# The first tile table behind chunk seven's variance power, tiles 0 and 1 a stage later, and first-layer weights by an on-chip copy from tile 8 on

**Trace summary.** One profiled execution on the slowest core, in us unless ns is written; L12 is line 12 of the kernel. 1 busy time (PEld: TensorE's weight loads), 2 busy tenths in 40 slices (PEclk: granted clock), 3 DMA queues, 4 the chain that ended last, 5 costly groups with the idle time before them and its releaser, 6 DMA issues.

```text
span 353.7 us, 10486 instructions
## 1 busy us (share of the span) xinstructions
PE 281.5 (80%) x3558; PEld 213.5 (60%) x3565; DVE 197.8 (56%) x550; ACT 195.4 (55%) x422; POOL 197.7 (56%) x286
## 2 busy tenths in 40 slices
PE   3587869989988888888977594887897797989960
PEld 1344455666675665665646453667886586979950
DVE  1823385777779787887797855665244212323220
ACT  1166676587588577676794652422753234645530
POOL 1343162463864864765757547273868555766781
PEclk9999996969989989999999569557999879999995
DMA  6106100100200201201001001263385887787820
GB/s 242 44 24 244 32 3 2 32 2 2 92 3 17 74 0 45 59 0 60 4 2 61 0 9 55 71 187 121 91 252 164 238 232 194 219 233 219 242 73 1
DMA packets 17370, 32.23 MB, mean 91 GB/s; under 512 B 3100, under 2 KB 9248, under 8 KB 17072
## 3 DMA queue, kind: packets, MB, share of 16 engines
q1 hardware_dynamic: 13968, 24.85, 24.0%
q0 software_dynamic: 2784, 6.32, 5.0%
q10 hardware_dynamic: 576, 0.53, 0.4%
HBM read 24.18 MB, written 7.95 MB: 91 GB/s over the span
## 4 chain that ended last, share of the span: by engine, by line
PE 30%; issue 18%; POOL 14%; DMA 13%; DVE 12%; ACT 9%; SPq 1%; POOLq 1%; ACTq 0%; DVEq 0%
DMA out<-ob,id_u 8%; PE so L683 4%; DVE pt L1117 3%; PE d L668 3%; DMA rin<-routed 3%; POOL rs L1270 3%; POOL routed L1339 3%; POOL out L606 3%; ACT kx L918 2%; PE d L705 2%; PE so L695 2%; PE d L723 2%; PE d L734 2%; PE d L836 2%; PE d L400 2%
## 5 line engine op out<-in xcount | busy, mean ns | idle before, releaser
L1339 POOL DMA_INDIRECT routed<-rows,slot x32 | 32.1, 1002 | 34.6 <-issue 22.4
L606 POOL DMA_INDIRECT out<-ob,id_u x39 | 39.0, 999 | 12.8 <-issue 9.6
L668 PE MATMUL d<-ybd,pack_sb 128*128 128x256 f32 x128 | 36.7, 438 | 1.9 <-ACT wb L913 1.1
L668 PEld LDWEIGHTS d<-ybd,pack_sb 128*128 128x128 f32 x128 | 27.2, 220 | 13.4 <-issue 5.5
L908 ACT ACTIVATE pr<-pr 128x512 f32<-128x512 f32 x32 | 19.8, 621 | 24.8 <-DVE pr L1103 24.8
L683 PE MATMUL so<-kx,qt 32*32 32x128 f32 x1024 | 32.5, 289 | 0.0
L1310 POOL TENSOR_TENSOR t<-pr 128x1024 f32<-128x1024 f32 x8 | 19.0, 2377 | 23.4 <-ACT pr L908 23.4
L683 PEld LDWEIGHTS so<-kx,qt 32*32 32x32 f32 x1024 | 25.1, 111 | 5.4 <-issue 4.1
L597 POOL TENSOR_TENSOR res<-rin,w1s 128x128 f32<-128x128 f32 x39 | 17.8, 455 | 17.0 <-DMA out<-ob,id_u 11.6
L400 PE MATMUL d<-xt,w1s 128*128 128x128 f32 x160 | 23.9, 295 | 3.8 <-issue 1.9
L412 PE MATMUL d<-pack_sb,mid 128*128 x160 | 25.1, 305 | 1.9 <-issue 1.7
(11 more groups left out here) (181 smaller groups left out, 649.6 us busy)
## 6 DMA issues: line engine op xcount, KB each, us to landing
w1s<-w SPq DMA_DIRECT2D x39, 322.0 KB, 3.3
rin<-routed SPq DMA_DIRECT2D x39, 128.5 KB
xb<-x_t SPq DMA_DIRECT2D x8, 256.0 KB, 3.1
pack_sb<-pack SPq DMA_DIRECT2D x1, 2048.0 KB, 8.2
pack_sb<-pack SPq DMA_DIRECT2D x1, 1096.0 KB, 5.8
routed<-pad SPq DMA_DIRECT2D x5, 128.5 KB
out<-ob,id_u POOLq DMA_INDIRECT x39
pack_sb<-pack SPq DMA_DIRECT2D x1, 566.5 KB, 7.3
```

The costliest lines, as they stand in the source:

```text
L606: pool.indirect_dma_start(out, bass.IndirectOffsetOnAxis(id_u[u][:, 0:1], 0), ob[u][:, :], None, bounds_check=N_TOK - 1, oob_is_err=False) ...
L668: mm = pe.matmul(dn[MIX_BANK[k]][:, u * 256:(u + 1) * 256], col["mix_w"][:, blk * P:(blk + 1) * P], ybd[:, :, :].rearrange("p o b -> p (o ...
L1339: pool.indirect_dma_start(routed, bass.IndirectOffsetOnAxis(slot[:, g:g + 1], 0), rows[:, g, :], None).then_inc(sem["scattered"], 16)
```

**Timings so far.**

| | us |
|---|---|
| median of 3 runs (356.4 to 358.23) | 356.48 |
| the profiled execution | 355.53 |
| its span, first to last instruction | 353.7 |
| PE busy in the span | 281.5 (80%) |
| POOL busy in the span | 197.7 (56%) |
| DVE busy in the span | 197.8 (56%) |

**Reference program.**

```python
w_bot = jnp.einsum('bg,got->bot', y, weight * mask[None, :, :])
x2 = jnp.einsum('bnt,bot->bno', x, w_bot) + bias
...                                    # layer norm, attention with 16 heads over 32 tokens
x = x + (o @ wo + bo)
hn2 = _layernorm(x, ln2_g, ln2_b).reshape(-1, h)
idx = jnp.argmax(hn2 @ gate_w + gate_b, axis=-1)
mid = jax.nn.relu(jnp.einsum('th,ehf->etf', hn2, w1) + b1[:, None, :])
y = jnp.einsum('etf,efh->eth', mid, w2) + b2[:, None, :]
moe = y[idx, jnp.arange(hn2.shape[0])]
return x + moe
```

**Change tried.** The first table (`table_pool`) leaves the end of m = 5 and stands in m = 6 behind the two instructions of the chunk's variance power (`rstd`). Its pair sums and its packing go apart on DVE: `first_pair` behind the last score subtraction, `first_b` behind the four transposes. PE's `pairs_pe` goes behind the last score block. Tiles 0 and 1 move back: turn(0) in front of the last value groups, hidden(0) and turn(1) behind them, output(0) to the end of m = 6, hidden(1) into m = 7; ACT's and DVE's parts follow. On POOL, in m = 6, the end of the table stood ahead of the power (L1268, L1270):

Behind each addition stands a copy with its register work. The diff, cut to its core:

```diff
+NDMA = 8
 PACK = [
     [("w2", E * F)],
+    [("w1b", E * W1_WIDTH)],
 ]
+        def weights(eng, s):
+            if s < NDMA:
+                wait_turn(eng, "w1_in", s, s % 4, 4)
+            else:
+                wait(eng, "w1_copy", s - NDMA + 1)
...
             for s in range(NT1):
                 load_rows(s)
-                load_w1(s)
+                if s < NDMA:
+                    load_w1(s)
...
             sp.wait_ge(sem["sched2"], SECOND_STEPS)
-            for s in range(NT1, NT1 + 3):
-                load_w1(s)
...
             for s in range(NT1, NT):
                 load_rows(s)
-                if s >= NT1 + 3:
-                    load_w1(s)
...
+            def copy(s):
+                u = s % 4
+                if s == NDMA:
+                    dve.wait_ge(sem["in4"], 16)
+                    dve.wait_ge(sem["sched1"], FIRST_STEPS)
+                if s == NT1:
+                    dve.wait_ge(sem["sched2"], SECOND_STEPS)
+                wait(dve, "mid_mm", s - 3)
+                wait(dve, "relu_a", 3 * (s - 3))
+                wait(dve, "relu_v", s - 3)
+                wait(dve, "res", 2 * (s - 3))
+                dve.tensor_copy(w1s[u][:, :], col["w1b"][:, bass.ds(expert(s) * W1_WIDTH, W1_WIDTH)]).then_inc(sem["w1_copy"], 1)
...
                 finish(s)
+                if NDMA <= s + 3 < NT:
+                    copy(s + 3)
...
+                if isinstance(a, int) and a == NC - 1:
+                    sp.dma_start(pk[4][:, :], packs[4]).then_inc(sem["in4"], 16)
...
                     rstd(rs2, mv2, "rstd2", "ln2", m)
+                    if isinstance(m, int) and m == SNAP:
+                        table_pool(pool)
...
-                if isinstance(m, int) and m == SNAP - 1:
-                    table_pool(pool)
```

More of the change, by code:

```diff
@@ L74, in sb @@
             return ctx.enter_context(nc.sbuf_tensor(name, shape, dt))
-        names = """in0 in1 in2 in3 in8 consts mix_masked setup setup2 split sel bias8_out bias_mm x_in0 x_in1
+        names = """in0 in1 in2 in3 in4 in8 consts mix_masked setup setup2 split sel bias8_out bias_mm x_in0 x_in1
             h_mm hs u_mm u_out uv uvs pow2 guard gv q8 y_mm y_out yb2 x1 ybd wb_mm wb_out
@@ L80, in build @@
             wo_mm xp ln2 rstd2 nmr2 hn2 resid tr2 hn2_t gate_mm pick rank_mm ids slot scattered
-            sched1 sched2 pads rows_in0 rows_in1 rows_in2 rows_in3 w1_in0 w1_in1 w1_in2 w1_in3 t_tr t_xt mid_mm relu_a relu_v out_mm
+            sched1 sched2 pads rows_in0 rows_in1 rows_in2 rows_in3 w1_in0 w1_in1 w1_in2 w1_in3 w1_copy t_tr t_xt mid_mm relu_a relu_v out_mm
             tiles_tr1 tiles_tr2 res fin stored0 stored1 stored2 stored3 held_pe held_dve held_pool""".split()
@@ L386, in hidden @@
             def hidden(s):
-                wait_turn(pe, "w1_in", s, s % 4, 4)
+                weights(pe, s)
                 if s == 0:
@@ L532, in moe_dve @@
         def moe_dve(dve):
+            expert = expert_words(dve)
+            def copy(s):
[10 more added lines that the diff above has]
+                dve.tensor_copy(w1s[u][:, :], col["w1b"][:, bass.ds(expert(s) * W1_WIDTH, W1_WIDTH)]).then_inc(sem["w1_copy"], 1)
             def relu(s):
@@ L592, in residual @@
                 wait(pool, "t_tr", s + 1)
-                wait_turn(pool, "w1_in", s, u, 4)
+                weights(pool, s)
                 wait(pool, "fin", s - 3)
@@ L734, in iteration @@
                     pe.matmul(dn[2][:, :], col["lora_b"], hs[:, :], start=False, stop=True).then_inc(sem["u_mm"], 1)
-                if late(m) and m == NC - 2:
-                    wait(pe, "hn_t", NC)
-                    wait(pe, "y_out", NC)
-                    wait(pe, "sched1", FIRST_PAIR)
-                    pairs_pe(pe, dn[2], "tiles_tr1")
                 if late(m) and m == NC - 1:
+                    hidden(1)
                     turn(2)
@@ L781, in iteration @@
                 if late(m) and m == NC - 2:
-                    turn(0)
+                    wait(pe, "hn_t", NC)
+                    wait(pe, "y_out", NC)
+                    wait(pe, "sched1", FIRST_PAIR)
+                    pairs_pe(pe, dn[2], "tiles_tr1")
                 if a is not None:
@@ L807, in iteration @@
                 if j is not None:
-                    if late(m) and m == NC - 2:
-                        hidden(0)
-                        turn(1)
                     wait(pe, "st", NI * (j + 1))
@@ L847, in iteration @@
                 if late(m) and m == NC - 2:
-                    pe.wait_ge(sem["in3"], 16)
-                    output(0)
+                    turn(0)
                 if j is not None:
                     values(range(2, NG)).then_inc(sem["pv_mm"], 1)
+                    if late(m) and m == NC - 2:
+                        hidden(0)
+                        turn(1)
                 if n is not None:
@@ L883, in iteration @@
                 if late(m) and m == NC - 2:
-                    hidden(1)
+                    pe.wait_ge(sem["in3"], 16)
+                    output(0)
             pe.wait_ge(sem["in0"], 16)
@@ L936, in iteration @@
                 if last:
+                    relu(1)
                     normed(2)
@@ L967, in iteration @@
                     normed(0)
-                    relu(0)
-                    normed(1)
                 if a is not None:
@@ L1018, in iteration @@
                 if isinstance(m, int) and m == NC - 2:
-                    relu(1)
+                    relu(0)
+                    normed(1)
                 if n is not None:
@@ L1132, in iteration @@
                     split_dve(dve)
+                early, last = (isinstance(m, int) and m == k for k in (NC - 2, NC - 1))
                 if m is not None:
@@ L1142, in iteration @@
                                       ALU.mult).then_inc(sem["o_t"], 1)
+                    if last:
+                        finish(0)
                     if a is not None:
@@ L1159, in iteration @@
                     shifted(j, range(0, 1))
-                early, last = (isinstance(m, int) and m == k for k in (NC - 2, NC - 1))
                 if last:
+                    relu(1)
                     finish(1)
@@ L1167, in iteration @@
                                              ALU.mult).then_inc(sem["nmr2"], 1)
-                if early:
-                    first_pair()
                 if last:
@@ L1177, in iteration @@
                     norm(bn, mv, lambda g: dn[0][:, g * P:(g + 1) * P], "ln1", n)
-                if early:
-                    first_b()
                 if j is not None:
@@ L1187, in iteration @@
                     shifted(j, range(3, NI))
+                if early:
+                    first_pair()
                 if j is not None:
@@ L1193, in iteration @@
                     turned(j, 3)
+                if early:
+                    first_b()
                 if last:
@@ L1227, in iteration @@
                     place(m, p)
-                if early:
-                    finish(0)
                 if j is not None:
@@ L1414 @@
     arrays = {f"pack{n}": np.ascontiguousarray(np.concatenate([parts[name] for name, _ in part], axis=1))
-              for n, part in enumerate(PACK)}
+              for n, part in enumerate(PACK[:4])}
     arrays["w1"] = np.ascontiguousarray(np.concatenate([w1, b1, b2], axis=2).transpose(1, 0, 2)).reshape(E * P, W1_WIDTH)
+    arrays["pack4"] = np.ascontiguousarray(arrays["w1"].reshape(E, P, W1_WIDTH).transpose(1, 0, 2)).reshape(P, E * W1_WIDTH)
     arrays["x_t"] = np.ascontiguousarray(a["x"].reshape(N_TOK, H).T)
```

**Estimate beforehand.** Bound: POOL's residuals waiting for stores, slowed mostly by weight loads, and PE's stop before the first table. Gains 2.5 + 1.7 + 6.7 + 2.8, together 13.7 us, gave span 340.0, median 343.0; forecast 340.5 to 346, range 338 to 351.

**Outcome.** Change in run time: -3.2%.

| | before | changed |
|---|---|---|
| median, us | 356.44 (355.62 to 358.23, 4 runs) | 345.14 (343.4 to 347.7, 4 runs) |
| ratio | 1 | 0.9682 [0.9608, 0.9757] |
| profiled execution, us | 355.53 | 347.7 |
| its span, us | 353.7 | 345.9 |

The change gains 11.3 us; 13.7 were forecast. The profiled execution of the changed kernel is the slowest of its four, and its loop runs late before the change has done anything: the scatter of m = 5 starts at 212.74 instead of 210.45. In the fourteen traces of this study it starts between 208.8 and 212.7, in no order that follows the kernels. I therefore count from that scatter wherever two traces are compared at a place ahead of the tiles.

The account below looks back on a forecast made before the run.

Parts of the forecast that it names:

- The table part: Chunk 7's power ahead of the first table: POOL's residual 2 starts 2.5 us earlier; rival that it fails, 0.07.
- The load of 2.6 MB: Weight table loaded once in the loop behind the last x chunk: 10.6 us long, costing nothing.
- Residuals 2 to 9: POOL's residuals of tiles 2 to 9: seven tiles at 1.95 and the scatter, 18.8 us for 20.53.
- Residual 9 to output 10: From POOL's residual of tile 9 to PE's second matmul group of tile 10: no gain or loss counted.
- beside other work, nothing on the path: DVE's 31 weight copies, 0.50 us each: DVE has room and PE reads each a whole tile later.
- Output 10 to 16: PE's second matmul groups of tiles 10 to 16: 11.7 us for 18.37, gaining 6.7.
- store loop: POOL's residual s+2 waits for store s-2 to land; rival: stays 2.2 us a tile, 349.8 us, chance 0.19.
- The border: Between the two tables, outputs of tiles 16 to 17: the same 6.2 us, nothing gained.
- Output 17 to 38: PE's second matmul groups of tiles 17 to 38: 21 x 1.95 = 41.0 us for 43.73, gaining 2.8.
- The collisions: DVE's copies and POOL exclude each other in the tiles: POOL loses 0.05 to 0.1 us per copy.
- the mutual blocking: Rival, tiles 10 to 38: copies and POOL block each other every tile, 2.45 to 2.6 us each; chance 0.09.
- PE alone: Rival in the tiles: PE alone sets the pace, 1.90 us a tile, 339.1 us in all; chance 0.13.

Follow-up runs that it names:

- both traces: Profiles of the changed kernel's first measurement (345.14 us, ratio 0.9682) and of its unchanged repeat on another chip (344.76 us, ratio 0.9699).
- short loads: Changed kernel with the 31 dropped weight loads issued into unread buffers, each only 64 of 644 columns; 348.62 us, ratio 0.9688.
- the loads kept: Changed kernel with the 31 dropped weight loads issued in full, with their old waits, into buffers nobody reads; 354.93 us, ratio 0.9968.
- The run with the reduction: Changed kernel with each weight copy made by a DVE reduction over an axis of one element; 344.58 us, ratio 0.9694.
- the version with the register load moved ahead: Changed kernel plus earlier second-table half, tiles 12 to 16 in the other PSUM bank, chunk eight's slots before the first copy, its register load earlier; 345.32 us.
- the version with the earlier half: Changed kernel with the second table's first half one tile earlier in DVE's row; 343.32 us, ratio 0.9583.
- the weight part alone: Kernel before, with only the first-layer weights from tile 8 on copied by DVE from a table loaded once; 349.59 us, ratio 0.9757.

**Why the prediction was right, and where its steps failed.**

**The table part** was right in kind and size at its own place: 2.5 us were forecast for residual 2, 3.1 came in both traces. The stop of 5.67 us became 1.71, the power follows its variance, PE waited 0.84 us for tile 0's rows. What I had not said is that such a gain has to get through the tiles: alone it ended at a ratio of 0.9985, which these runs can't tell from nothing.

**The load of 2.6 MB** took 10.4 us and cost nothing: the scatters of m = 2 and 3 are 25.5 us apart in both traces. 10.6 were forecast; 8.2 us scaled from 2048 to 2576 KB give 10.3.

**Residuals 2 to 9** took 19.35 us; 18.8 were forecast.

**Residual 9 to output 10** was to stay at 1.56 and took 5.15. This is the largest miss, 3.6 us. The step that failed: "beside other work, nothing on the path". I had priced the copies from a stretch from 320 to 340, where DVE is 30% busy. Between tiles 8 and 11 DVE also works for chunk eight and the second table, and PE's transpose stands behind that table. Ahead of it came four copies of 0.50 to 0.73 us, idle time of 1.11 us in front of the first, and a table half that took 0.87 us longer, for a reason that no run isolates. Of the 2.88 us that PE then waited 1.12 had been there before. The clock, low from 271.8 to 275.2 behind that stop, added to the loss. The cover was missing in one stretch.

**Output 10 to 16** was to take 6 x 1.95 = 11.7 and took 13.19. Two steps failed. One is the pace: I read 1.90 from tiles beyond 17, where the output has a bank of its own, and used it for tiles whose first layer waits for an addition out of the shared bank. In the trace of before this was to be seen, in the same outputs as the earlier trace rows, without an idle time that named it:

```profile
272.68 1.15 PE L412 MATMUL so<-pack_sb,mid 128*128 x8
...
274.96 1.15 PE L412 MATMUL d<-pack_sb,mid 128*128 x8
```

2.28 us with nothing late. The other is the reading of the 18.37 us before. I took them for the store loop at 3.06 us a tile; 6.8 of them, from 281.0 to 287.8, ran at half the clock, a term that the prediction doesn't have. The gain of 5.2 for a forecast of 6.7 is thus in part luck: it holds time that came back with the clock.

**The border** took 5.12 instead of the 6.2 that I left as they were: 1.1 gained. With short loads it took 5.8, at full clock as well, so most of it is lost again with a second load a tile, however small. The 8.8 with the loads kept say little, since there the clock was low.

**Output 17 to 38** took 40.60; 41.0 were forecast. The size was right and the picture was not. There was no steady turn of 2.2 us before: of the 21 distances between additions 13 were 1.95 or less, and 3.85, 2.84 and 2.40 held most of the loss. The longest of them in the trace of before, on SP's timeline (a row load) and PE's (the turn that awaits it):

```profile
309.40 0.33 SPq L347 DMA_DIRECT2D rin<-routed  x1
```

```profile
313.71 0.33 PE L384 MATMUL d<-pack_sb,rin 128*128 128x128 f32 x1 [0.58 <-DMA rin<-routed]
```

The row load was issued in time, 1.93 us behind the one before, and took 4.3 us. At 313.75 POOL's residual starts, behind a wait of 1.56 us for the store issued at 308.70. Both transfers were late at once, at a DMA share of 0.78 from 300 to 320. Less traffic makes such stops rare; a mean over 21 tiles hid them.

**The collisions** were put at 0.05 to 0.1 us a copy. Per tile POOL's residual grew by 0.038, its cast (205 ns, 183 before) by 0.022 and the store issue by 0.008: 0.07. The Trainium skill ("SBUF — State Buffer", section "Who interferes with whom") says that the second to come blocks fully, and that a reduction on trn2 never takes part. The run with the reduction agrees with the second: POOL's residual takes 0.462 us beside it, 0.455 with no copies at all. Of the first the runs show the loss only: copies stretched from 0.50 to as much as 0.73 us, and 0.07 us a tile on POOL of a possible 0.50.

**The sum.** Against 13.7: table part +0.6, residuals -0.5, the second table -3.6, tiles 10 to 16 -1.5, the border +1.1, the late tiles +0.4, together 10.2; the two traces, counted from the scatter of m = 5, give 10.1 and 10.3, the medians 11.3 and 10.7. So 343.0 was 2 us low, with misses of 5.6 us partly made up by 2.1 that were not forecast either. The store loop at 2.2 and the mutual blocking are refuted; PE alone (39.9 us for tiles 17 to 38) and the forecast (41.0) lie on either side of what was measured there.

**What to carry to other kernels.**

Work moved onto an engine with room on average must be laid against that engine's queue at its fullest place, and against whoever stands behind it there. A pace read in one stretch holds only where the same buffers and banks are used. Before a mean per tile is called a loop's period, list the single distances: a few stops and a slow turn have the same mean and other cures. And before a stretch is put down to waits, look at its granted clock.

**What the runs showed of the hardware.**

A DVE reduction over an axis of one element moves 128x644 numbers in 0.824 us for the copy's 0.50 to 0.73, and POOL's residual takes 0.462 us beside it, nearly the 0.455 of before.

A copy costs DVE more than its own time where it needs a new word of the table with the experts' numbers: ahead of the copies of tiles 8, 16, 17, 25 and 33 DVE is idle for 0.72 to 1.11 us in the changed kernel, ahead of no other for more than 0.53. In the version with the register load moved ahead the idle time at tile 8 is gone. The prediction priced the copy alone.

TensorE's granted clock fell behind the 2.88 us stop: the stretch from 272 to 276 of the changed kernel, then of the version with the earlier half, where PE had no such stop.

```profile
272.00:276.00 4.00, 4.00 (x23) 3.92 (x24) 1.45 (x5) 1.24 (x4) 3.03 (x6) 0.60 0.55 135
```

```profile
272.00:276.00 4.00, 3.96 (x31) 3.42 (x30) 2.22 (x10) 2.30 (x8) 1.62 (x4) 1.00 0.82 225
```

0.60 of full speed on average against 1.00: the first groups behind the stop ran at the lower level, 1.2 GHz (1.92 us for a first-layer group that takes 1.06 in the earlier trace rows; with the weight part alone 1.91, behind 2.87 us of waiting). The stop cost more than its length, as did the stops ahead of 281.0 in the kernel before.
